# Six sums of |W| placed differently in ScalarE's list of one recurrence step

**Profile.** One profiled execution on the slowest core, in us unless ns is written; L12 is line 12 of the kernel. 1 busy time (PEld: TensorE's weight loads), 2 busy tenths in 40 slices (PEclk: granted clock), 3 DMA queues, 4 the chain that ended last, 5 costly groups with the idle time before them and its releaser, 6 DMA issues.

```text
span 860.7 us, 23728 instructions
## 1 busy us (share of the span) xinstructions
PE 821.1 (95%) x10076; PEld 657.2 (76%) x10076; DVE 739.4 (86%) x1206; ACT 504.4 (59%) x728; POOL 138.6 (16%) x197
## 2 busy tenths in 40 slices
PE   7899998999999999999999999999999978999997
PEld 6788888889898888989886888888888845444443
DVE  5999987899897988989685789888988989999995
ACT  4576562655637465562735335444553467999994
POOL 1001020100201010010102000000000123676431
PEclk9999997999999999999999999999999999999999
DMA  8431013030120302011720430332132120333321
GB/s 239 136 105 47 25 42 95 15 98 17 50 77 14 112 14 75 16 50 56 265 78 26 172 123 25 124 146 85 62 146 98 43 97 25 109 124 111 100 73 50
DMA packets 36552, 72.41 MB, mean 84 GB/s; under 512 B 6080, under 2 KB 6976, under 8 KB 35432
## 3 DMA queue, kind: packets, MB, share of 16 engines
q1 hardware_dynamic: 35912, 68.93, 24.3%
q0 software_dynamic: 544, 2.10, 0.7%
HBM read 58.39 MB, written 12.58 MB: 82 GB/s over the span
## 4 chain that ended last, share of the span: by engine, by line
PE 62%; DVE 18%; issue 7%; ACT 6%; POOL 4%; DMA 2%; DVEq 0%; POOLq 0%; ACTq 0%
PE P L62 9%; PE P L63 8%; PE P L64 8%; PE S L870 5%; PE P L2577 5%; PE S L2591 5%; POOL sm L393 3%; DVE xf L1252 3%; DVE E L2163 2%; PE P L888 2%; PE S L2023 2%; DVE rec L2169 2%; PE S L62 2%; PE S L63 1%; PE S L64 1%
## 5 line engine op out<-in xcount | busy, mean ns | idle before, releaser
L393 POOL TENSOR_TENSOR sm<-sm,mhalf 128x16 f32<-128x16 f32 x8 | 28.6, 3581 | 224.3 <-DVE sm L1347 224.3
L2591 PE MATMUL S<-wq,hqT 128*128 128x512 bf16 x256 | 60.2, 380 | 2.4 <-ACT hqT L2515 2.0
L870 PE MATMUL S<-R,K 64*64 64x32 f32 x3072 | 57.5, 223 | 4.4 <-DVE K L1298 3.3
L870 PEld LDWEIGHTS S<-R,K 64*64 64x64 f32 x3072 | 51.7, 138 | 12.1 <-issue 5.8
L2577 PE MATMUL P<-wq,xqT 128*128 128x512 bf16 x256 | 59.6, 387 | 1.2 <-ACT xqT L2493 1.2
L1834 ACT ACTIVATE E<-E 128x2048 f32<-128x2048 f32 x16 | 30.6, 1913 | 46.4 <-DVE E L2163 46.4
L2163 DVE TENSOR_SCALAR E<-S,upper 128x2048 f32<-128x2048 f32 x16 | 37.6, 2349 | 22.0 <-PE S L2010 21.8
L2169 DVE RECIPROCAL rec<-S 128x512 f32<-128x512 f32 x16 | 53.6, 3350 | 1.2 <-PE S L2025 1.2
L1252 DVE TENSOR_TENSOR xf<-P,xx 128x1024 f32<-128x1024 f32 x40 | 48.7, 1218 | 4.0 <-PE P L777 3.6
L1259 DVE TENSOR_TENSOR xf<-xf,xnT 128x1024 f32<-128x1024 f32 x40 | 49.1, 1227 | 1.0
L2577 PEld LDWEIGHTS P<-wq,xqT 128*128 128x128 bf16 x256 | 24.7, 99 | 29.3 <-issue 2.3
(11 more groups left out here) (303 smaller groups left out, 2683.3 us busy)
## 6 DMA issues: line engine op xcount, KB each, us to landing
wch<-in_wff SPq DMA_DIRECT2D x32, 256.0 KB, 3.1
cwch<-in_wff SPq DMA_DIRECT2D x8, 1024.0 KB, 6.7
xt<-in_x SPq DMA_DIRECT2D x8, 512.0 KB, 4.5
y<-in_x SPq DMA_DIRECT2D x8, 512.0 KB, 4.1
out<-y SPq DMA_DIRECT2D x8, 512.0 KB, 3.6
cxt<-out SPq DMA_DIRECT2D x8, 512.0 KB, 4.1
ct<-in_ctx SPq DMA_DIRECT2D x8, 512.0 KB, 4.7
cxr<-out SPq DMA_DIRECT2D x8, 512.0 KB, 6.8
```

What stands on the lines that cost most here:

```text
L393: pool.tensor_tensor(sm[:, 2, :], sm[:, 1, :], mhalf[:, 0:2 * H], ALU.pow).then_inc(y_rstd, 1)
L870: mm = pe.matmul(ps[half_rows(side), par, b, k, :], K[head_rows(par), r % 2, at:at + HALF], right_tokens(par, g, side, i), start=True, sto ...
L2591: mm = pe.matmul(O[:, :], hqT[b % 2][:, k, :], w2q[:, k, :], start=k == 0, stop=k == NF - 1)
```

**Timings so far.**

- median of 3 runs: 858.71 us (857.88 to 862.35)
- the profiled execution: 862.53 us, its span 860.7 us, granted clock 0.99
- PE busy: 821.1 us (95%)
- DVE busy: 739.4 us (86%)
- ACT busy: 504.4 us (59%), 728 instructions
- chain that ended last: PE 62%, DVE 18%, issue 7%, ACT 6%, POOL 4%, DMA 2%

**Computes.**

```python
def _weight_quant(w):
    scale = jnp.clip(jnp.mean(jnp.abs(w)), EPS_W)
    return jnp.clip(jnp.round(w / scale), -1, 1) * scale
...
a = jnp.tanh(xxx @ time_maa_w1).reshape(B, T, 5, D)
m = jnp.einsum('btfd,fdc->fbtc', a, time_maa_w2)
...
y = _wkv6(r, k, v, w, time_faaaa)      # the recurrence over 128 tokens, head by head
...
x = x + _L0_attn_ref(_layernorm(x, axis=-1), ...)
x = x + _L0_xattn_ref(_layernorm(x, axis=-1), ctx_2048, ...)
x = x + _L0_ffn_ref(_layernorm(x, axis=-1), ...)
```

**Modification.** Only ScalarE's list of the step with q = 1 changes. The first part of pair 2 is summed behind narrow_tanh in place of behind decay_tanh, the second behind decay_tanh in place of behind hi(p, 3), the third behind hi(p, 3) and ahead of normalize, and only the fourth stays behind normalize. The steps with q > 1 keep their order.

```diff
@@ step(n, p, q, r) of scalar
                 stack_first(p)
                 stack_middle(p)
                 narrow_tanh(p)
+                if q == 1:
+                    abs_sum(p, 0)
             if t_:
                 accept_wide(r, 5)
                 accept_wide(r, 6)
@@
             if f:
                 decay_tanh(p)
-                abs_sum(p, 0 if q == 1 else 1)
+                abs_sum(p, 1)
             if t_:
                 square_y(r)
@@
             if f:
                 hi(p, 3)
-                abs_sum(p, 1 if q == 1 else 2)
+                abs_sum(p, 2)
             if n is not None:
                 normalize(n)
             if f:
-                if q == 1:
-                    abs_sum(p, 2)
                 abs_sum(p, 3)
```

**Forecast.** The prediction saw a chain of waits through both end-of-step loads, ScalarE to VectorE to TensorE, then half clock. From 858.7 us it took 6.8 won and added 0.5 paid: 852.4 us, range 850.5 to 856.5.

**After the run.** About level: a run takes 0.49% less time than it did.

The changed kernel took 855.34 us (median of 8 runs, 853.69 to 857.72), the kernel before 860.07 us (8 runs, 856.11 to 862.35, the three of the median before among them). The ratio is 0.9951 with a 95% interval of 0.9932 to 0.9970: 4.7 us faster by the medians, 2.6 to 5.8 us by the interval. Over 21 further executions in a later session, beside four of the experiments, the kernel before had a median of 860.92 us.

The account below looks back on a forecast made before the run.

Parts of the forecast that it names:

- The wait at the end goes away: End of ScalarE's list in the changed step: one sum left, its load starting near 125.4, ScalarE free about 3.8 us earlier.
- The half clock behind TensorE's pause goes away: Next step, behind TensorE's idle time: 10.10 us of work falls to 5.80, 4.3 us, within 6.8 of 7.0 us won.
- the remaining 2.5 of the forecast: Next step: the pause's part of the forecast 6.8 us won, beside the 4.3 us of half clock.
- The added sum behind the tanh costs 0.5 us: Changed step: ScalarE delayed about 0.75 us, VectorE's low half of the g factors has a quarter microsecond slack, 0.5 us paid.
- The sum: Whole kernel: 858.7 - 6.8 + 0.5 = 852.4 us.
- The steps behind pass the gain on: Steps after the shortened one: fed by TensorE, they should pass the gain on; no size of their own.
- the way to the other side: Added sum costs 0.75 us, half clock moves to another pause, its 4.3 us stay: about 859.5 us; within 0.5% had 0.17.

**Why the prediction came out as it did.**

The main cause of the gain is the one that the prediction named: with two sums of |W| back to back at the end of the step, each behind its own load through one buffer, ScalarE waited 1.00 and 3.06 us before it could split xr into its high and low part for the next step; VectorE then waited 3.05 us for that split, and TensorE 2.54 us for VectorE. With one sum there ScalarE waits 0.50 us and VectorE not at all, and the next step takes 50.3 us in place of 57.2. The forecast was 852.4 us from 858.7, 6.3 us faster; measured were 4.7 us (860.07 to 855.34, ratio 0.9951, interval 0.9932 to 0.9970). The way is right, the time lies in the range of 850.5 to 856.5 us, and the gain is smaller than forecast by more than its interval allows. The time is 2.9 us above the forecast: about 1.6 us because the gain is smaller, and about 1.4 us because the forecast started from the median of three executions, 858.7 us, where eight gave 860.07.

- *The wait at the end goes away.* Right. With all early sums moved as in the change but two left at the end, the wait for the last load was 3.37 us again, that step took 53.2 us, and the whole kernel gained 2.7 us. With one sum at the end and no sum behind the tanh it took 50.2 us and the kernel 854.5 us. That the rows of x for the residual sum are loaded earlier is a small part of the cause: they were early in the first of these two as well, and VectorE's wait for them, 0.51 us in the kernel before, was gone there.
- *The half clock behind TensorE's pause goes away, 4.3 us of it, and with the pause itself 6.8 us are won in every execution.* This is the step that failed, in its size. In the profiled pair it came out, 6.9 us. But the half clock was taken from one profile, an execution of 862.53 us, as if each execution had it, and was taken off a median of 858.7 us, of three executions of which two (857.88 and 858.71 us) were as fast as those that turned out to be without it; their own mean clocks are not on record. Half speed for 10.1 us lowers the mean clock of a run by 0.006 (0.5 x 10.1 / 860). Of 21 executions of the kernel before, 15 had a mean clock of 0.990 or less and a median of 861.3 us, and 6 had 0.992 or more and 857.8 us, 3.5 us less. In the next session it was 6 of 9, 861.1 against 857.9 us. With TensorE's pause in the kernel before filled by three products that nobody reads, the clock stayed at 1.00, that step was 3.4 us shorter, the median was 858.15 us and none of six executions was under 0.992. So the half clock costs 3.4 us and not 4.3, since VectorE, busy for all of the 10 us from 137 to 147 us there, sets the pace once TensorE is fast, and 21 executions in 30 have it: 2.4 us on the average. The wait itself costs 3.5 us in each and not the remaining 2.5 of the forecast: its price goes with what VectorE waited (3.05 us for the split and 0.51 us for the rows of x), not with TensorE's pause of 2.54 us. That a low mean clock is this fall is worked out, not seen in each execution: the mean clock adds up all falls, and every profiled execution has others between 685 and 725 us. But none of the 38 executions of the five kernels whose profile shows no fall of 10 us was under 0.992. Within those kernels a higher mean clock doesn't go with a shorter time: the changed kernel's one execution at 0.996 was its slowest, 857.72 us.
- *The added sum behind the tanh costs 0.5 us.* Right: from the tanh on ScalarE that stands ahead of it to the next step it is 31.5 us in the four kernels without that sum and 32.0 in the three with it, and VectorE waits 0.54 us for the low half of the g factors where it had not waited.
- *The sum.* With the half clock weighted by how often it comes, 3.5 + 2.4 - 0.5 = 5.4 us, inside the measured 2.6 to 5.8; the forecast's 6.3 lies outside. The 5.4 is worked out behind the result, from the runs, and is itself 0.7 us above the medians' 4.7.
- *The steps behind pass the gain on.* Nearly. They do up to 424 us, but in the profiled execution a later pause of 1.97 us, which both kernels have, was followed by a fall of the clock only in the changed one, and 1.6 us went. It looks like what the prediction named as the way to the other side, a half clock that is moved rather than removed, but the runs don't tie it to the change: of six profiled kernels with this pause two show the fall, the changed one and the kernel before with twenty filler products at the earlier pause. How often it happens in each wasn't settled: with that pause filled in the changed kernel the clock held there, but the filler held up the products behind it by 0.9 us, and the time was 855.9 us.
- *The sum of that way to the other side, 859.5 us,* was wrong in itself. The half clock is already in the 858.7 us, so where it stays it cancels nothing: with the forecast's own terms, 2.5 us of wait won and 0.75 us paid, it comes to about 857.0 us.

The Trainium skill, "TensorE: Matmul & The Clock Gate", section "What's actually happening", says that the clock has two levels and that the activity window behind it runs freely, without regard to the kernel, so that the same program meets it at another phase from run to run. What the runs show fits that: 0.50 and 1.00 (1.2 and 2.4 GHz) are the levels seen, a pause of 1.97 us was followed by a fall in one trace and not in the other, one of 1.80 us was not, and behind the pause of 2.54 us in the kernel before the mean clock points to a fall in 21 of 30 executions. That it is the phase which decides between them no run here shows.

**What to carry to other kernels.**

With a single buffer between a queue and its consumer, two uses back to back put a whole load on the consumer's list; spread them so that each load hides behind other work, above all at the end of a step, where the next step's first operation waits in the same list. When a profile shows a half clock behind a pause, look at the mean clock of all timed runs before counting its price in full: it may be in some executions and not in others, and a price taken from a slow execution must not be taken off a median of fast ones. When several engines stand in one wait, look at the wait of each: here the step grew by VectorE's 3.5 us and not by TensorE's 2.5. Each moved piece has its own price at its new place, to be read from the slack of what follows it on the engine that is the bottleneck, here 0.5 us for a sum of 0.75 us with a quarter of a microsecond of slack.

**What the runs showed of the hardware.**

- The same pause is followed by a fall of TensorE's clock in some executions only: of six profiled kernels with a pause of 1.96 or 1.97 us ahead of the same projection, two show it. The fall has no fixed length: 10.1 us at 0.50 behind a pause of 2.54 us in the kernel before, 3.3 us (463.0 to 466.3 us) behind that of 1.97 us in the changed one. A pause of 1.80 us had none behind it.
- Filling TensorE's pause with work that nobody reads won 2.6 us (ratio 0.9974, 0.9955 to 0.9992) with three wide products, while twenty narrow ones in the same pause made the kernel 5.8 us slower (1.0070, 1.0045 to 1.0095): a float32 product of 128 by 128 by 128 ran as two passes and took 0.23 us, twice what I had counted, so that they held up the work behind them, and some 270 us later TensorE stood for 4.54 us with no releaser in the profile while the DMA engines were full. Why it stood there is not shown.
